# Graph kernel: one bfloat16 pass for the counts of the edge stream, one-row products for the degrees

### What is the reference?

```python
e_sum = segment_sum(edge_attr, col, num_segments=6250)
cnt   = segment_sum(ones(206250), col, num_segments=6250)
e_agg = e_sum / maximum(cnt, 1.0)[:, None]
x = layernorm(x + relu(concat([x, e_agg, u[batch]]) @ W1 + b1) @ W2 + b2)
agg = segment_sum(x[src], dst, num_segments=6250)
h = relu(bn(((1 + eps) * x + agg) @ W1b + b1b))
x = layernorm(x + bn(h @ W2b + b2b) + x)
```

### What does the change do?

The counts in `seg` are whole numbers in float32; the upper 16 bits of such a word are read as a bfloat16, and one bfloat16 product with `place16`, a bfloat16 copy of `place`, takes the place of the float32 one. The degrees of a block come from seven products of one row of `acc` (its upper halves again, 1 x 128 as weights) with a single 1, into one bank, in place of seven float32 transposes; VectorE reads them with one copy in place of two. `turn_counts` stays for a second path of the program that isn't taken with these inputs.

```diff
--- before.py
+++ after.py
@@ -128,6 +128,9 @@
         sweep_sum = hot16[:, 0, :, :, :].rearrange("p h w j -> p (h w j)")[:, 0:P]
         seg = sb("seg", [P, 2, D + 1])
         place = sb("place", [P, SPAN])
+        place16 = sb("place16", [P, SPAN], BF16)
+        seg_words = seg[:, :, :].rearrange("p b c -> p (b c)").bitcast(BF16).rearrange("p (b c) -> p b c", b=2)
+        counted = acc[:, :, :].rearrange("p a c -> p (a c)").bitcast(BF16).rearrange("p (a c w) -> p a c w", a=2, w=2)
         sources = sb("sources", [P, 2, BT, SLOTS], I32)
         yn = sb("yn", [P, 2, BT, D])
         stats = sb("stats", [P, BT, 6])
@@ -930,9 +933,13 @@
             def count_degrees(s, b):
                 dve.wait_ge(s["deg_mm"], b + 1)
                 c = b * BT
-                for bank, n in ((0, 4), (1, BT - 4)):
-                    last = nc.vector.tensor_copy(deg[:, c + 4 * bank:c + 4 * bank + n],
-                                                 tile_ps[bank][:, 0:n * P].rearrange("p (t c) -> p t c", c=P)[:, :, 0])
+                if s is L0:
+                    last = nc.vector.tensor_copy(deg[:, c:c + BT], tile_ps[0][:, 0:BT])
+                else:
+                    for bank, n in ((0, 4), (1, BT - 4)):
+                        last = nc.vector.tensor_copy(
+                            deg[:, c + 4 * bank:c + 4 * bank + n],
+                            tile_ps[bank][:, 0:n * P].rearrange("p (t c) -> p t c", c=P)[:, :, 0])
                 last.then_inc(s["deg_read"], 1)
                 dve.wait_ge(s["deg_read"], b + 1)
                 nc.vector.tensor_scalar(rdeg[:, c:c + BT], deg[:, c:c + BT], 1.0, None, ALU.max
@@ -1110,7 +1117,8 @@
             for h in range(UG):
                 rows_h = slice(h * WIN, (h + 1) * WIN)
                 last = nc.vector.tensor_copy(place[rows_h, OFFSETS[h]:OFFSETS[h] + WIN], ident[rows_h, rows_h])
-            last.then_inc(place_made, 1)
+            step(last)
+            nc.vector.tensor_copy(place16[:, :], place[:, :]).then_inc(place_made, 1)
             dve.wait_ge(acc_zero, 1)
             for u in range(UNITS):
                 if u + 2 < UNITS:
@@ -1289,8 +1297,9 @@
                     pe.wait_ge(group_added, u - 1)
                 pe.wait_ge(seg_copied, u + 1)
                 nc.tensor.matmul(turn_ps[u % 2][:, 0:SPAN], seg[:, u % 2, 0:D], place[:, :], start=True, stop=True)
-                nc.tensor.matmul(turn_ps[u % 2][:, SPAN:2 * SPAN], seg[:, u % 2, D:D + 1].to_broadcast([P, P]),
-                                 place[:, :], start=True, stop=True).then_inc(seg_turned, 1)
+                nc.tensor.matmul(turn_ps[u % 2][:, SPAN:2 * SPAN],
+                                 seg_words[:, u % 2, 2 * D + 1:2 * D + 2].to_broadcast([P, P]),
+                                 place16[:, :], start=True, stop=True).then_inc(seg_turned, 1)
 
             def turn_counts(s, b):
                 if b:
@@ -1298,6 +1307,15 @@
                 for t in range(BT):
                     last = nc.tensor.transpose(tile_ps[t // 4][:, (t % 4) * P:(t % 4 + 1) * P],
                                                acc[:, 1, b * BLK + t * P:b * BLK + (t + 1) * P], ident[:, :])
+                last.then_inc(s["deg_mm"], 1)
+
+            def read_counts(s, b):
+                if b:
+                    pe.wait_ge(s["y_read"], b)
+                for t in range(BT):
+                    c = b * BLK + t * P
+                    last = nc.tensor.matmul(tile_ps[0][:, t:t + 1], counted[0:1, 1, c:c + P, 1], ones16[0:1, 0:1],
+                                            start=True, stop=True)
                 last.then_inc(s["deg_mm"], 1)
 
             def sum_tiles(s, b):
@@ -1367,7 +1385,7 @@
                 b = behind(u, 1)
                 if b is not None:
                     pe.wait_ge(group_added, READY[b])
-                    turn_counts(L0, b)
+                    read_counts(L0, b)
                 b = behind(u, 3)
                 if b is not None:
                     sum_tiles(L0, b)
```

### Where does the old version spend its time?

The page is one execution under the profiler, slowest core; times in us unless marked ns, Lnnn a source line. Parts: engine busy times, 40 slices in busy tenths (PEclk is TensorE's granted clock), DMA queues, the critical chain, the costliest instruction groups (busy, mean ns, idle before and its releaser), DMA issues.

```text
span 764.3 us, 24927 instructions
## 1 busy us (share of the span) xinstructions
PE 681.6 (89%) x10379; PEld 574.2 (75%) x10379; DVE 521.0 (68%) x825; ACT 480.6 (63%) x705; POOL 99.4 (13%) x90
## 2 busy tenths in 40 slices
PE   1788998989899898983999999999999999999971
PEld 1567777776768676672889999999999999999751
DVE  5464454353536254389798999999999999995364
ACT  1423435454544535465888888888888888887384
POOL 7220202213130401231000000000000000003300
PEclk9976899999999899996999999999999999999996
DMA  8999999999999989400000000000000000000023
GB/s 284 335 394 390 352 355 382 383 383 361 355 385 358 381 277 391 178 6 8 2 3 0 0 0 0 0 0 0 0 0 0 0 0 0 0 0 2 1 74 98
DMA packets 70490, 117.26 MB, mean 153 GB/s; under 512 B 8707, under 2 KB 15965, under 8 KB 70401
## 3 DMA queue, kind: packets, MB, share of 16 engines
q1 hardware_dynamic: 68849, 114.65, 41.8%
q0 software_dynamic: 1568, 1.61, 0.7%
HBM read 113.03 MB, written 4.03 MB: 153 GB/s over the span
## 4 chain that ended last, share of the span: by engine, by line
PE 80%; DVE 8%; ACT 5%; issue 4%; DMA 1%; SPq 1%; DVEq 0%; ACTq 0%
PE psC L375 35%; PE psB L1276 13%; PE psB L348 11%; PE psC L1291 4%; PE psB L1331 3%; PE psC L1292 3%; PE psB L1279 3%; PE psC L1351 3%; PE psB L1336 2%; ACT zn L813 2%; DVE zn L887 1%; ACT xn L717 1%; DVE ring L314 1%; DMA ring<-in_edge_attr 1%; DVE stats L992 1%
## 5 line engine op out<-in xcount | busy, mean ns | idle before, releaser
L375 PE MATMUL psC<-acc 128*128 128x256 f16 x2401 | 293.2, 274 | 0.0
L375 PEld LDWEIGHTS psC<-acc 128*128 128x128 f16 x2401 | 226.2, 98 | 29.4
L314 DVE TENSOR_TENSOR ring<-zn,lo_iota 128x8192 bf16<-128x8192 bf16 x49 | 216.5, 4418 | 0.0
L360 ACT ACTIVATE acc<-psB 128x784 int32<-128x784 f32 x196 | 154.5, 815 | 44.0 <-PE psB L348 44.0
L336 ACT ACTIVATE index<-index,row_scale 128x1568 bf16<-128x1568 bf16 x98 | 156.3, 1597 | 16.7 <-DVE index L323 16.5
L670 ACT ACTIVATE onehot<-hot 128x512 f32<-128x512 bf16 x101 | 67.8, 672 | 138.0 <-DVE hot L913 136.2
L926 DVE TENSOR_TENSOR acc<-acc,psC 128x140 f32 x101 | 30.4, 301 | 158.8 <-PE psC L1292 151.2
L348 PE MATMUL psB<-index,ring 128*128 128x49 bf16 x3136 | 107.6, 187 | 13.8 <-ACT index L336 13.1
L348 PEld LDWEIGHTS psB<-index,ring 128*128 128x128 bf16 x3136 | 103.4, 97 | 19.3 <-issue 13.2
L1276 PE MATMUL psB<-ring,onehot 128*32 128x128 f32 x2592 | 98.0, 294 | 15.8 <-issue 13.8
L1276 PEld LDWEIGHTS psB<-ring,onehot 128*32 128x32 f32 x2592 | 73.3, 117 | 33.1 <-issue 29.1
(11 more groups left out here) (176 smaller groups left out, 659.4 us busy)
## 6 DMA issues: line engine op xcount, KB each, us to landing
ring<-in_edge_attr SPq DMA_DIRECT2D x324, 256.0 KB
zn<-in_edge_attr SPq DMA_DIRECT2D x80, 256.0 KB
out_rows<-zn SPq DMA_DIRECT2D x6, 448.0 KB
src_pad<-in_src SPq DMA_DIRECT2D x1, 805.5 KB
sources<-src_pad,start_i POOLq DMA_INDIRECT x49
zn<-in_dst SPq DMA_DIRECT2D x1, 768.0 KB
w1a_s<-in_L_gnn_W SPq DMA_DIRECT2D x1, 384.0 KB, 3.4
out_rows<-zn SPq DMA_DIRECT2D x1, 384.0 KB
```

Source lines behind the costliest of these rows:

```text
L314: nc.vector.tensor_tensor(out=lo_hot[:, 1 - tb, :, :, :], in0=tile_of(slot, t)[:, 0:PAIRS].rearrange("p (g q) -> p g q", q=Q).unsqueeze(2) ...
L360: nc.scalar.activation(count_words[:, tb, :, GP * g:GP * (g + 1)].rearrange("p h (a k) -> p h a k", a=2), psB[g % 2][:, :, 0:8 * TILES].re ...
L375: last = nc.tensor.matmul(psC[tb][:, 0:2 * D], counts16[:, tb, h, :], x16[:, h, :, :].rearrange("p a f -> p (a f)"), start=(h == 0), stop= ...
```

### What were the times without the change?

| | before |
|---|---|
| timed runs | 766.15 us median of 3 (762.59 to 769.61) |
| profiled execution, its span | 766.13 us, 764.3 us |
| busy, whole span | PE 681.6, PEld 574.2, DVE 521.0, ACT 480.6, POOL 99.4 us |
| PE busy, 60 to 130 us | 65.87 of 70 us, granted clock 0.90 |
| PE busy, 200 to 270 us | 64.19 of 70 us, granted clock 0.95 |
| L1291, sums placed, float32, x202 | 44.7 us busy |
| L1292, counts placed, float32, x202 | 41.4 us busy |
| L1299, transposes of counts, x49 | 7.3 us busy |

### What was predicted before the run?

Loads at about 394 GB/s and TensorE were taken to limit the edge stream in turns. Of 19 us freed, 6 us in the stream plus 1.5 us behind the last load came off 766.15 us: 758.7 us, range 749 to 768.

### What happened to the run time?

The kernel now needs 1.4% less time.

| | before | after |
|---|---|---|
| timed runs, median | 768.76 us of 13 (762.59 to 771.92) | 758.23 us of 13 (752.99 to 764.58) |
| after / before | | 0.9858, 95% interval 0.9832 to 0.9883 |
| profiled execution, its span | 766.13 us, 764.3 us | 754.98 us, 753.2 us |
| PE busy, whole span | 681.6 us | 658.7 us |
| first copy of a unit's sums to the last, 101 units (ScalarE's rows) | 29.9 to 327.6 us | 29.9 to 314.6 us |

The kernel is faster by 1.4%, with the interval 1.2 to 1.7%. Two of the 13 executions after, at 764.35 and 764.58 us, count as slow and are left out of the ratio. In the traces the stream from the first unit to the last is shorter by 13.0 us and the span by 11.1 us; the part behind it does the same work and took 1.9 us longer (438.6 against 436.7 us from the last copy to the end).

A forecast was written before the change was run, and what follows sets the result against it.

The forecast's parts named there:

- A unit's counts cost 0.22 us, and 0.06 to 0.08 us afterwards: Edge stream, placing of counts on TensorE: saves 0.15 us a unit, 15 us over 101 units.
- The degrees free 4 us of TensorE, which count like the others: Blocks' degrees: transposes of 0.98 us become seven products of 0.39 us, 4 us over seven blocks, in the 19 us total.
- For most of the stream the loads are at their best rate and TensorE waits for edges: Edge stream, first 330 us: loads mostly at 390 to 394 GB/s, TensorE busy for only 4.38 of 6 us.
- Only where TensorE comes last does the time return; 6 us for the stream and 1.5 us behind its last load: Of 19 us freed, 6 us return in the stream, 1.5 us in some six units and the last block's degrees.
- The shortfalls of the loads from 394 GB/s: Slices three to sixteen of the stream: 369 GB/s short in all, so 17.9 us gain at most.
- The loads are the other limit: Edge stream: loads at about 390 to 394 GB/s take turns with TensorE as limit, so only part of 19 us returns.
- The clock could turn it round: Light stretches: less busy TensorE falls to half clock more often; three more dips give 774 us; slower by over 1%: 0.07.
- the dips that were priced at 5 us each: Falls of TensorE to half clock, as at 258 us in the stream, about 5 us lost a dip.

The follow-up runs named there:

- light loads: Kernels before and after, each with 7 of 16 of a unit's edge rows loaded from unit 5 on: 760.29 us (ratio 0.9890) and 747.43 us (0.9741).

### Why was the prediction right?

The time came down by 10.5 us in the medians (768.76 to 758.23 us) because TensorE has 16 to 19 us less to do for the counts of the 101 units, in a stream in which TensorE's work came last for most of the time. The cause is shown twice: the counts' bfloat16 product alone, with the degrees left as they were, took 756.88 us (ratio 0.9871); and the whole change with that product issued four times over, which occupies TensorE again by 10.1 us, took 764.47 us, some 6.6 us (3 us to either side) of them back.

The forecast of 758.7 us lies closer to 758.23 us than its parts deserve. It took 7.5 us off 766.15 us, the median of three executions; the gain was 10.5 us off 768.76 us, the median of 13. The 3 us that the gain was short and the 2.6 us that the start was low nearly cancel, which is luck.

- *A unit's counts cost 0.22 us, and 0.06 to 0.08 us afterwards.* The step is right and a little too careful. The new product takes 0.03 us; with what the next product lost by it, 0.16 to 0.19 us a unit were freed, where 0.15 was forecast.
- *The degrees free 4 us of TensorE, which count like the others.* This step failed, though it is small. The transposes did shrink, from 0.98 to 0.32 us a block, yet with the degrees changed alone the kernel took 771.49 us, ratio 1.0038 (0.9998 to 1.0078), no gain. Why is open between two readings. In the traces ScalarE's normalization of an earlier block, 2.79 us, holds TensorE up at the same place, and its chain runs beside the transposes. And the mean granted clock of that kernel was 0.948, against 0.958 before, which is an estimate of 3 to 4 us lost (at 3.3 us for 0.01, from the executions of six kernels).
- *For most of the stream the loads are at their best rate and TensorE waits for edges.* This reading of the kernel before was wrong. In the stretch that it rests on (394 GB/s, TensorE busy for 4.38 of 6 us) TensorE's one wait, 1.88 us, was for ScalarE's copy to `seg`; in the whole stream of before only 0.2 us of waits were named as loads. With 7 of 16 of the bytes of the edge rows loaded, the kernel before took the same time within 0.2 us in two stretches of 14 units, and 760.29 us against 767.72 us as a whole.
- *Only where TensorE comes last does the time return; 6 us for the stream and 1.5 us behind its last load.* The mechanism held and the size was too small. The shortfalls of the loads from 394 GB/s, which were taken as the bound, shrank from 17.9 us to 7.9 us (369 to 166 GB/s, times the slice, over 394): 10 us returned where I had guessed 6. In the last twelve units 3.1 us came back, and 3.2 us with light loads, where I had 1.5. Of 22.9 us less busy time of TensorE, 11.1 us left the span in the profiled executions and 11.6 us became idle time.
- *The loads are the other limit.* This became true by the change. Of the new idle time 8.7 us stand in front of loads, and in three stretches the full loads cost the new kernel 1.7 to 3.1 us each against light ones. They are not the only one: with light loads TensorE still stood idle, for the one-hot matrices of VectorE and ScalarE and for the copies to `seg`. How the half that didn't return splits between loads, these chains and the clock is open.
- *The clock could turn it round.* It didn't turn it round, but it took a part. The profiled executions don't show that, with 0.959 before and 0.958 after: over the 11 executions that enter the ratio the mean was 0.951 after, and over 23 executions it was 0.958 before. Within the 11, the one at 0.941 took 761.4 us and those at 0.957 and 0.958 took 753.0 to 755.5 us. At some 3.3 us for 0.01 of clock the loss is an estimate of 2 to 3 us, half of one of the dips that were priced at 5 us each. In the profiled executions the clock fell once in the stream behind its first 90 us before (near 258 us) and twice after (near 191 and 232 us).

Which part of the change lowers the clock was not tested. The means point to the one-row products of the degrees: with the counts' product alone the four executions had 0.958, as before, and with the degrees alone the ten had 0.948. A run that keeps TensorE occupied at the boundaries of the blocks would have decided it.

### What carries over to other kernels?

In a stream where two limits take turns, free time of the engine that looks full comes back by a half to two thirds here, for removing it (9.9 of 16 to 19 us) and for putting it back (6.6 of 10.1 us); with the intervals of these runs both shares are rough. A high rate of the loads beside an idle TensorE doesn't show that TensorE waits for them: read what ended the wait. Price each piece at the place where it runs: the seven savings at the boundaries of the blocks gave nothing that could be measured, and the hundred smaller ones in the units' own chain gave the whole gain. Compare the granted clock over all executions, and not that of the profiled one alone. Whole numbers up to 256 in float32 can be read as bfloat16 by their upper halves in place, so that such a product needs no conversion.

### What did the runs show of the hardware?

The same placing of 70 columns took TensorE 0.22 us as a float32 product and 0.03 us as a bfloat16 one, a ratio of about 7. Four bfloat16 passes in a row with the same weights' address took 0.13 us, 0.09 us less than the one float32 product. The weight load of the float32 product is recorded twice a unit with a median of 192 ns each, that of the bfloat16 one once with 148 ns. The Trainium skill, in "FP8 and Floating Point Precision", section "TensorE Precision Notes", counts four passes for true float32; by the rows here four passes alone are 0.13 of the 0.22 us, and I did not separate what the rest is. In "TensorE: Matmul & The Clock Gate", section "Back-to-back issue gap", the Trainium skill gives columns / 2.4 + 2.5 ns for the gap of an isolated matmul at the full clock, an estimate of 32 ns for 70 columns, and says that this counts too little at few columns where each matmul has its own weight load. Here the product has its own weight load, and the trace agrees with the formula all the same: 0.03 us.

The mean granted clock differed from kernel to kernel: 0.958 before (23 executions) and 0.958 with the counts' product alone (4), but 0.951 after (11), 0.948 with the degrees alone (10) and 0.943 with the sums placed by bfloat16 too (4). Within one kernel 0.01 of it was worth 2.4 and 4.0 us in the two with the most executions.
